# A decoder's first local attention fetches keys earlier in its queue, and the first feed-forward's weights come in fewer, wider transfers

**Trace summary.** One profiled execution on the slowest core, in us unless ns is written; L12 is line 12 of the kernel. 1 busy time (PEld: TensorE's weight loads), 2 busy tenths in 40 slices (PEclk: granted clock), 3 DMA queues, 4 the chain that ended last, 5 costly groups with the idle time before them and its releaser, 6 DMA issues. The chain is left out here.

```text
span 8550.7 us, 171417 instructions
## 1 busy us (share of the span) xinstructions
PE 6917.2 (81%) x67522; PEld 4386.5 (51%) x67522; DVE 5108.0 (60%) x9274; ACT 3660.2 (43%) x5860; POOL 1768.8 (21%) x1967
## 2 busy tenths in 40 slices
PE   4553766888887999998997999993888488869997
PEld 3331644666664666664555666661444255525555
DVE  3333337888873777772224777763887566664444
ACT  2222333666654666663232666663221244432221
POOL 1110000111112222220001222221444222223332
PEclk6665767999987999999996999996999688889998
DMA  3331001011011444440003444440000477710000
GB/s 86 109 102 45 0 15 27 20 27 28 20 26 53 111 107 107 106 100 30 0 5 84 105 106 105 107 95 11 1 1 0 97 141 147 139 37 5 5 5 8
DMA packets 608227, 496.01 MB, mean 58 GB/s; under 512 B 263066, under 2 KB 503634, under 8 KB 605810
## 3 DMA queue, kind: packets, MB, share of 16 engines
q1 hardware_dynamic: 599174, 482.33, 24.2%
q10 hardware_dynamic: 8400, 4.58, 0.2%
HBM read 420.96 MB, written 65.32 MB: 57 GB/s over the span
## 5 line engine op out<-in xcount | busy, mean ns | idle before, releaser
L3116 DVE TENSOR_REDUCE L_xattn_mx<-L_xattn_pm 128x1 f32<-128x386 f32 (+2 forms) x4096 | 2098.3, 571 | 663.4 <-PE L_xattn_pm L2980 661.0
L3086 ACT ACTIVATE L_xattn_E<-L_xattn_sc 128x800 f32<-128x800 f32 (+2 forms) x1664 | 1329.0, 836 | 886.0 <-PE L_xattn_sc L3023 695.3
L2980 PE MATMUL L_xattn_pm<-L_xattn_k,L_xattn_qb 128*128 128x386 bf16 (+2 forms) x4096 | 1231.4, 354 | 209.1 <-issue 130.2
L3023 PE MATMUL L_xattn_sc<-L_xattn_QS,L_xattn_KS 128*128 128x200 bf16 (+4 forms) x9728 | 1079.8, 242 | 47.1 <-ACT L_xattn_E L3086 45.3
L3008 PE MATMUL L_xattn_po<-L_xattn_E,L_xattn_v 128*9 128x100 f32 (+4 forms) x32768 | 927.1, 254 | 0.4 <-ACT L_xattn_E L3086 0.3
L3023 PEld LDWEIGHTS L_xattn_sc<-L_xattn_QS,L_xattn_KS 128*128 128x128 bf16 (+2 forms) x9728 | 711.2, 102 | 419.7 <-issue 217.9
L3008 PEld LDWEIGHTS L_xattn_po<-L_xattn_E,L_xattn_v 128*9 128x9 f32 (+4 forms) x32768 | 670.4, 93 | 225.5 <-issue 168.2
L2980 PEld LDWEIGHTS L_xattn_pm<-L_xattn_k,L_xattn_qb 128*128 128x128 bf16 (+1 forms) x4096 | 398.3, 105 | 569.0 <-DVE L_xattn_mx L3116 314.4
L2930 POOL COPY L_xattn_v<-L_xattn_kv 128x1408 f32<-128x1408 f32 x96 | 130.4, 1358 | 1904.8 <-PE L_xattn_po L3008 1904.6
L3086 ACT ACTIVATE L_xattn_E<-L_xattn_sc,L_xattn_biasT 128x800 f32<-128x800 f32 (+1 forms) x384 | 353.6, 925 | 383.1 <-PE L_xattn_sc L3023 379.7
L301 DVE TENSOR_TENSOR l1f_h<-l1f_sg,l1f_u 128x400 f32<-128x400 f32 x256 | 145.7, 571 | 392.1 <-PE l1f_u L276 351.9
(11 more groups left out here) (614 smaller groups left out, 12303.0 us busy)
## 6 DMA issues: line engine op xcount, KB each, us to landing
L_xattn_KS<-kparts SPq DMA_DIRECT2D x576, 361.0 KB
L_xattn_kv<-in_ctx_dram SPq DMA_DIRECT2D x96, 704.0 KB
kparts<-l0a_part SPq DMA_DIRECT2D x32, 1083.0 KB, 5.3
L_xattn_k<-kparts SPq DMA_DIRECT2D x96, 361.0 KB
l0a_kc<-in_ctx_dram SPq DMA_DIRECT2D x32, 704.0 KB
L_xattn_QS<-L_xattn_qparts SPq DMA_DIRECT2D x768, 12.5 KB
L_xattn_KS<-L_xattn_ownparts SPq DMA_DIRECT2D x384, 25.0 KB
l1a_kdram<-l1a_kd SPq DMA_DIRECT2D x64, 117.2 KB
```

Source lines behind the costliest of these rows:

```text
L2980: nc.tensor.matmul(pm[bank][0:r, 0:width], qb16[p][:, w * WQ:w * WQ + r], k16[p][:, 0 if own else w // (H // 2), cols], start=True, stop=T ...
L3023: ins = nc.tensor.matmul(sc[n % 2][0:r, at:at + GC], KS[p][:, g, first[j]:first[j] + r], QSw[p][:, g * GC:(g + 1) * GC], start=True, stop= ...
L3086: nc.scalar.activation(E[n % NE][0:r, :].rearrange("s (e w) -> s e w", e=2), src, ACT.Exp, bias=0.0 if own else biasT[0:r, j, bass.ds(b, 1 ...
L3116: nc.vector.reduce_max(mx[p][0:r, w, c:c + 1], pm[bank][0:r, 0:min(KW, KEYS - c * KW)], AX).then_inc(z["emptied"], 1)
```

**Starting point.**

| What | Value |
|---|---|
| Time, median of 3 runs | 8552.13 us (8538.72 to 8559.15) |
| The profiled execution | 8552.42 us, span 8550.7 us |
| Stores of the parts, 32, first and last issue | 80.2 and 603.6 us: 16.9 us for each batch |
| Store of the parts, issue to landing | 5.3 us (median) |
| TensorE busy, 100 to 600 us | 275.9 of 500 us |
| Issues of the weights, 103 | 625.4 to 674.3 us |
| Turning of the weights begins | 862.4 us |

**Reference program.**

```python
# x: 32 batches x 100 tokens x 128 channels, ctx: 32 x 1444 x 256, float32
x = _layernorm(x + _L0_attn_ref(x, ...))            # windowed attention, 16 heads, window 7
x = _layernorm(x + _L0_xattn_ref(x, ctx, lens, ...)) # counts boundaries from lens, mixes in ctx rows
x = _layernorm(x + _L0_ffn_ref(x, gate_w, Wg, Wu, Wd, Ws_g, Ws_u, Ws_d))  # 16 experts of 256 + a shared one
...                                                  # three more layers
# later cross attentions use ctx[:, :, 0:128] as keys
```

**Modification.** The fetch of the keys of batch b + 2 stands ahead of the wait for, and the store of, the parts of batch b. The weights' block of its own is gone: only the memory is set aside ahead of the cross attention, and SyncE issues the transfers within the block of the count, ahead of its wait for the count. All gate rows of the experts come in one transfer, all up rows in another, each down matrix whole, and the shared expert's and the gate by themselves: 22 transfers by the loops (1 + 2 + 2 + 16 + 1); the order of the turned pieces follows, 103 as before.

```diff
+def place_ahead(nc, k, s, shapes, pieces):
+    k["nat"], k["nat_in"], k["nat_shapes"] = s.sb("nat", [128, len(shapes), 128]), s.sem("nat_in"), shapes
+    k["nat_pieces"] = [(k["nat"][0:r, n:n + m, 0:c].rearrange("o n i -> o (n i)") if flat else k["nat"][0:r, n:n + m, 0:c], src)
+                       for n, m, r, c, flat, src in pieces]
...
-            pe.wait_ge(k["nat_in"], 16 * len(dsts))
+            pe.wait_ge(k["nat_in"], 16 * len(k["nat_pieces"]))
...
             for b in range(B):
+                if b + 2 < B:
+                    fetch(b + 2)
                 sp.wait_ge(low, b + 1)
                 sp.dma_start(k["kparts"][b].rearrange("n d s -> d n s"), part[b % 2][:]).then_inc(parts_out[b % 2], 16)
-                if b + 2 < B:
-                    fetch(b + 2)
...
                 def _(sp):
+                    for dst, src in k["nat_pieces"]:
+                        sp.dma_start(dst, src).then_inc(k["nat_in"], 16)
                     sp.wait_ge(m, 8)
                     sp.dma_start(plug_d, cnt[:]).then_inc(m, 16)
...
+    rows = lambda w: w.rearrange("(c f) d -> f c d", f=128)
+    many = lambda w: w.rearrange("e (c f) d -> f (e c) d", f=128)
+    pieces = [(0, 1, shapes[0][0], shapes[0][1], True, a["L0_ffn_gate_w"])]
+    at = 1
+    for n in ("g", "u"):
+        pieces += [(at, EC, 128, D, False, many(a[f"L0_ffn_W{n}"])), (at + EC, FC, 128, D, False, rows(a[f"L0_ffn_Ws_{n}"]))]
+        at += EC + FC
+    for e in range(E):
+        pieces.append((at + e * FC, FC, D, 128, True, a["L0_ffn_Wd"][e]))
+    pieces.append((at + EC, FC, D, 128, True, a["L0_ffn_Ws_d"]))
...
-            fetch_ahead(nc, k, Stage(nc, ahead, "l0fw"), l0_ffn_weights(a))
+            place_ahead(nc, k, Stage(nc, ahead, "l0fw"), *l0_ffn_weights(a))
```

More of the change, by code:

```diff
@@ L183, in _ @@
                 scale(g)
[L186 to L193, removed]
+def place_ahead(nc, k, s, shapes, pieces):
+    k["nat"], k["nat_in"], k["nat_shapes"] = s.sb("nat", [128, len(shapes), 128]), s.sem("nat_in"), shapes
+    k["nat_pieces"] = [(k["nat"][0:r, n:n + m, 0:c].rearrange("o n i -> o (n i)") if flat else k["nat"][0:r, n:n + m, 0:c], src)
+                       for n, m, r, c, flat, src in pieces]
 def transpose_fetched(nc, k, tag, dsts):
     W, NB = 4, 4
-    nat, src = k["nat"], k["nat_src"]
+    nat, shapes = k["nat"], k["nat_shapes"]
     with ExitStack() as ctx:
@@ L216, in _ @@
                 for n in group(g):
-                    o, i = src[n].shape
+                    o, i = shapes[n]
                     ins = nc.tensor.transpose(bank[g % NB][0:i, n % W * 128:n % W * 128 + o], nat[0:o, n, 0:i], k["ident"][0:o, 0:o])
@@ L983, in l0_ffn_weights @@
     E, F = a["L0_ffn_Wg"].shape[0], a["L0_ffn_Wg"].shape[1]
[L984 to L991, removed]
+    FC = F // 128
+    EC = E * FC
+    shapes = [tuple(a["L0_ffn_gate_w"].shape)] + [(128, D)] * (2 * (EC + FC)) + [(D, 128)] * (EC + FC)
+    rows = lambda w: w.rearrange("(c f) d -> f c d", f=128)
[8 more added lines that the diff above has]
+    pieces.append((at + EC, FC, D, 128, True, a["L0_ffn_Ws_d"]))
+    return shapes, pieces
 def l0_ffn(nc, k, a):
@@ L1013, in l0_ffn @@
         dst = [gT[:]]
[L1014 to L1017, removed]
+        for to in (wgT, wuT):
+            dst += [to[:, e, c * 128:c * 128 + 128] for e in range(E + 1) for c in range(FC)]
+        dst += [wdT[:, e, c, :] for e in range(E + 1) for c in range(FC)]
         transpose_fetched(nc, k, "l0ft", dst)
```

**Predicted.** The prediction took a loop through memory, not an engine, to pace the first local attention's key batches. From 8552 us it took 174 for the attention and 50 for the weights: 8328 us, range 8275 to 8395.

**Outcome.** Change in run time: -3.2%.

The changed kernel takes 8276.80 us (three runs, 8276.37 to 8276.82) against 8552.13 us: 275.3 us less, a ratio of 0.968 with a 95% interval of 0.9658 to 0.9702. The profiled execution took 8276.37 us, its span is 8274.7 us. The forecast of 8328 us was 51 us too high; the time lies 1.8 us above the lower end of its range.

The account below looks back on a forecast made before the run.

Parts of the forecast that it names:

- a hop of about 17 us: First local attention: a loop through memory sets the pace; spanning two batches, its hop costs 8.5 us each, no longer binding.
- The microsecond: First local attention: about a microsecond per batch added for waits on the softmax chain and key copies, giving 11.3 us.
- The fixed work: First local attention: TensorE's own work binds next, busy 275.9 of 500 us over the stage, or 9.3 us a batch.
- freed about 50 us: Weights before the cross attention: 22 transfers, estimated at 30 us, hide beside VectorE's counting, which frees about 50 us.
- The other side: VectorE and ScalarE waits refill the key wait; wide transfers delay the count's result 50 us or more: 8560 us; slower 0.01.

**Why the prediction was right, and which term was mis-sized.**

**The main cause.** The keys of each batch are fetched, turned on TensorE, split into three bfloat16 parts and stored. They were fetched a batch too late: the fetch of a batch stood behind the store of the parts of the batch two ahead of it, and that store waited for the split's last step. Moving the fetch ahead by one batch, and nothing else, took 202.5 us off (8546.58 to 8344.09 us), some three quarters of the whole change's 275.3, and brought the batches of keys from 16.9 to 10.1 us apart. The prediction said so: a hop of about 17 us from one batch's keys to the next batch's would span two batches and stop binding. TensorE's wait for keys fell from 207.1 us to 17.3, in eight waits of at most 2.5 us.

Why one hop counts one batch, although the fetch is two batches ahead, the prediction did not say. The split lags by a batch. In the trace before, the last split part that GpSimd starts at 316.46 us is not of the batch that TensorE began to turn at 310.59, whose own first split part starts only at 316.83:

```profile
310.59 1.11 PE L610 MATMUL l0a_pc<-ident,l0a_kc 128*128 128x128 f32 x4 [2.91 <-DMA l0a_kc<-in_ctx_dram]
...
316.83 1.41 ACT L671 ACTIVATE l0a_part<-l0a_kT 128x1444 bf16<-128x1444 f32 x1
```

So the split of one batch ends, and frees the next fetch, some 9 us after the turning of the following batch began, and 8 us later the fetched keys are turned.

**Two things held the fetch back.** When the fetch was put ahead of the store but still behind the wait for the split, a batch took 13.8 us and TensorE waited 129.4 us for keys. Taking the store from in front of the fetch was thus worth 3.1 us for a batch; taking the wait for the split away as well, another 3.7 us, after which the loop no longer sets the pace. The share of the wait is not exact, since the store still ran beside the fetch in that kernel.

**The term that was mis-sized.** The prediction took TensorE's 9.3 us of work for a batch as fixed, took the key wait off and added about a microsecond of new waits: 11.3 us for a batch and 174 us saved. Measured were 10.1 us and 211.6 us (523.4 us from the first store to the last, then 311.8). The microsecond came out right: beside the key wait, TensorE stood still 31.4 us in that stretch before (524 - 285.5 - 207.1) and 49.9 us after (312 - 244.8 - 17.3); with the 17.3 us of key wait left, that makes 35.8 us, or 1.2 for each of 31 periods. About half of it is key wait that stayed, which the prediction had put at nothing. Of the 18.5 us of other waits, 10.1 came in the wait for VectorE's products of the scores (2.5 to 12.6) and 5.8 in that for ScalarE's copies of the keys (1.4 to 7.2). The fixed work was the term that was wrong: 9.3 us for a batch in the prediction, 7.9 measured (244.8 over 31). For nearly the same matmuls TensorE was busy 285.5 us before and 244.8 us after, 40.7 us less or 1.3 us for a batch, and its granted clock rose from 0.62 to 0.73. The median turn of a key tile took 421 ns before and 319 ns after, between the same shortest (247 ns) and nearly the same longest (476 and 477 ns): the same instruction, more often at the upper of the two clock levels, 2.4 GHz, and less often at 1.2. The turns before, then after (shortest, median and longest in ns, then first and last start):

```profile
L610 PE MATMUL l0a_pc<-ident,l0a_kc x384: 247/421/476, 64.9 to 594.1; 128*128 128x128 f32 x192
...
L608 PE MATMUL l0a_pc<-ident,l0a_kc x384: 247/319/477, 65.0 to 384.1; 128*128 128x128 f32 x192
```

Before, TensorE had stood waiting for keys 30 times, up to 10.4 us each. The kernel with the fetch ahead of the store alone, where 129.4 us of key wait remain, lies between the two in clock (0.66) and busy time (268.1 us). The row gives the stretch, the busy time of TensorE, its weight loads, VectorE, ScalarE and GpSimd, then the granted clock, the transfer share and GB/s:

```profile
81.00:509.00 428.00, 268.10 (x1034) 181.68 (x1035) 182.22 (x203) 147.53 (x188) 90.58 (x31) 0.66 0.40 133
```

In these three kernels, the less TensorE waits for keys, the higher its clock and the shorter the same work. That the clock did it was read from these rows and not tested by itself; the kernel with only the fetch moved shows the same 244.8 us.

The Trainium skill, in "TensorE: Matmul & The Clock Gate", section "What's actually happening", puts it so: "the default state is throttled, and activity releases the throttle." The trace agrees: in the changed kernel the granted clock is 1.00 in the norm pass, where TensorE is busy 17.7 of 23 us, and 0.50 through the count behind it, where it is busy 1.25 of 83 us:

```profile
394.00:417.00 23.00, 17.71 (x50) 8.36 (x48) 7.53 (x13) 12.90 (x25) 0.00 (x0) 1.00 0.13 49
...
419.00:502.00 83.00, 1.25 (x5) 0.69 (x4) 57.92 (x212) 2.24 (x3) 2.32 (x11) 0.50 0.35 99
```

**The weights.** The prediction freed about 50 us: 49 us in which SyncE issued 103 transfers in a block of its own while the other engines stood, hidden in future beside VectorE's count. The stretch from the last store of the parts to VectorE's first use of the count in the cross attention fell by 48.0 us (156.0 to 108.0), and this part alone took 46.2 us off the time (8546.58 to 8500.34). The place alone wins it. With 103 narrow transfers beside the count the stretch took 109.0 us, with 22 wide ones 108.0. Width alone wins half: in a block of their own the wide ones still cost 24.5 us more than beside the count (132.5 us), the narrow ones 48.

The Trainium skill, in "DMA: Bandwidth & Descriptors", under "Measured", gives for transfers issued by GpSimd the rule to batch them to 1 MiB and more. Here SyncE issues them, and only two of the 22 are that large, 2 MB each. The trace agrees in direction: 271 GB/s in the 23 us of the wide issues against 132 GB/s for the narrow ones. Once hidden beside the count, that speed was worth no more than 1 us of the stretch, which is within its scatter (106.9 us with the fetch put back and the weights left wide).

**What the sum left out.** The attention and the weights together brought VectorE's first use of the count 257.8 us forward, and the span ended 276.0 us earlier. The last 18.2 us lie in stages that the change does not touch, 12.5 of them in the last feed-forward: 862.6 us in the trace before, 850.1 after. In another execution of the changed kernel that stage took 862.7 us, for the same 7040 matmuls. The kernel with only the fetch moved and the one with only the weights' part had 862 us as well; the kernel with the 103 narrow transfers beside the count had 850.1 in the fastest of its executions, the traced one. So the 12.5 us are two levels that one and the same program shows, told apart by the granted clock of the stage (0.94 and 0.97), and no effect that holds in every run. What picks the level, and whether the changed kernel meets the better one more often, stays open.

**Near the edge of the range.** The span's saving was 276.0 us and the forecast 224. Of the 52 us between them 37.6 lie in the attention and 18.2 in the later stages; the weights (48.0 for 50) and a start of the stores that came 1.8 us later take 3.8 back. Both large misses went the same way, and the time lies only 1.8 us above the range's lower end of 8275. That is partly luck: a second set of executions has a median of 8270.87 us, below that end, where the kernel before took 8543.96.

**The other side.** The way to no gain, that waits of VectorE and ScalarE would refill the key wait and that the wide transfers would hold up the count's result, did not come about: TensorE's idle time beside the key wait grew by 18.5 us, where all of the key wait would have been 207, and SyncE was done with the issues early enough to stand 41.8 us waiting for the count.

**What to carry to other kernels.**

Where a fetch stands in a queue behind a wait for something that it does not need, count how many batches the loop spans: the hop divided by that number is the pace, until something else binds, and a fetch moved ahead by one batch can change it with no engine made faster. When a wait of TensorE is taken away, read what its matmuls would cost at the better clock, since busy time measured between waits is not a fixed amount. For transfers issued while everything else stands, first look for a stretch in which the issuing queue waits anyway; here their width mattered only where they were not hidden.

**What the runs showed of the hardware.**

A short transfer can hold the issuing queue far longer than a long one. The issues of the weights in the changed kernel (SyncE's queue: shortest, median and longest in ns, then first and last start):

```profile
L892 SPq DMA_DIRECT2D l0fw_nat<-in_L_ffn_Wg_dram x1: 879/879/879, 424.6 to 424.6; - x1
L892 SPq DMA_DIRECT2D l0fw_nat<-in_L_ffn_Ws_g_dram x1: 5017/5017/5017, 425.6 to 425.6; - x1
...
L892 SPq DMA_DIRECT2D l0fw_nat<-in_L_ffn_Wu_dram x1: 719/719/719, 430.8 to 430.8; - x1
L892 SPq DMA_DIRECT2D l0fw_nat<-in_L_ffn_Ws_u_dram x1: 7423/7423/7423, 431.6 to 431.6; - x1
```

The 16 experts' rows, 2 MB in one transfer, were issued in 0.88 us, and the shared expert's 128 KB right behind them took 5.0 us to issue; with the second pair it was 0.72 and 7.4 us. The other three traces with these transfers show the same, 5.2 to 5.3 us and 6.7 to 7.4 us. Each time the long issue came right behind a 2 MB transfer, and these two short transfers make up 12.4 of the 23 us that the 22 issues took. In the attention of the kernel before, the fetch's second transfer of 18 KB, issued behind a store of 1.1 MB and a first transfer of 0.7 MB, held the queue for 2.07 us (median); with the store put behind it, for 0.68. Why the issue stands is not shown by these runs.

The second thing not expected was the two lengths of the last feed-forward, 850 and 863 us, for the same instructions. A gain of less than 13 us in this program needs the stage's own times, not only the total.
